# The stage before the first scan is built anew: dt weights multiplied out, Softplus in one function, loads and queues reordered

### What is the reference?

```python
x = layernorm(x + attn(x)); x = layernorm(x + ffn(x))      # ffn: 8 dense experts, silu(x@wg) * (x@wu) @ wd
# attn: x + mamba(layernorm(x)), then a second layernorm and a relu FFN
xi, z = split(x @ in_proj_w.T)
xc = silu(causal_depthwise_conv(xi, conv_w, 4 taps) + conv_b)      # 256 channels
dt, B, C = split(xc @ x_proj_w.T)                                   # 8, 16, 16 columns
dt = softplus(dt @ dt_proj_w.T + dt_proj_b);  A = -exp(A_log)
h_t = exp(dt*A) * h_(t-1) + dt * B_t * xc;    y_t = sum_n h_t C_t   # 16 states n
y = (y + D*xc) * silu(z);  return y @ out_proj_w.T
```

### What was edited?

- dt_proj and the dt rows of x_proj are multiplied on the chip into `wdt` (256x256, f32) while the first loads run; dt then comes from `xc` by four f32 products, without x_proj and its split.
- Softplus is one ScalarE function, with a table load ahead of it and one behind; the VectorE part is gone.
- The input weights are loaded in two halves, the taps as one row broadcast by the DMA in two parts, experts 3 to 5 and the tail weights in another order.
- `u` of chunk 0 is made on GpSimd; the diagonals of D move from VectorE to ScalarE, the raw copies of B and C from ScalarE to VectorE, the split of expert 1 behind the first scans, that of expert 2 to ScalarE; GpSimd's splits 1 and 2 and the bias sum lie between its products.

```diff
+            load_x(0)
+            sp.dma_start(win_sb[:, 0:DI], win[:, 0:DI]).then_inc(win_loaded, DMA)
+            load_x(1)
             sp.dma_start(xproj_sb[:, :, :], xproj.rearrange("(t p) n -> p t n", p=P)).then_inc(xproj_loaded, DMA)
-            sp.dma_start(dtw[:, :], dtproj).then_inc(dtw_loaded, DMA)
+            sp.dma_start(win_sb[:, DI:2 * DI], win[:, DI:2 * DI]).then_inc(winz_loaded, DMA)
             for e in range(STAGE_RING):
                 load_expert(e)
             store_bc(0)
             for q in range(1, B_RING):
                 load_b(0, q)
-            for e in range(STAGE_RING, 6):
-                load_expert(e)
             sp.dma_start(wout_sb[:, :, :], wout.rearrange("(t p) n -> p t n", p=P)).then_inc(tailw_loaded, DMA)
             sp.dma_start(w1_sb[:, :], w1).then_inc(tailw_loaded, DMA)
             sp.dma_start(w2_sb[:, :, :], w2.rearrange("(k p) n -> p k n", p=P)).then_inc(tailw_loaded, DMA)
             for q in range(B_RING, NQ):
                 load_b(0, q)
+            for e in range(STAGE_RING, 6):
+                load_expert(e)
...
-            def dt_proj(c):
-
-                pe.wait_ge(bc_ready, c + 1)
-                pe.wait_ge(dtw_split, 2)
-                since(pe, xc_ready, NT * NCH * c)
+            def fold_dt():
+
+                pe.wait_ge(rank_loaded, DMA)
                 for t in range(NT):
-                    mm(ps_dt[c][:, tile(t)], dtw_hi[:, blk(t)], bc[:, c, :], start=True, stop=False)
-                    last = mm(ps_dt[c][:, tile(t)], dtw_lo[:, blk(t)], bc[:, c, :], start=False, stop=True)
-                last.then_inc(dt_done, 1)
+                    last = mm(ps_m[:, tile(t)], rank_sb[:, blk(t)], rank_sb[:, DI:2 * DI], start=True, stop=True)
+                last.then_inc(wdt_done, 1)
+
+            def dt_proj(c, k):
+
+                pe.wait_ge(xc_ready, NT * c + k + 1)
+                if k == 0:
+                    pe.wait_ge(wdt_ready, 1)
+                for t in range(NT):
+                    last = mm(ps_dt[c][:, tile(t)], wdt[:, k, blk(t)], xc[:, c, tile(k)], start=(k == 0 and t == 0),
+                              stop=(k == NT - 1 and t == NT - 1))
+                if k == NT - 1:
+                    last.then_inc(dt_done, 1)
...
-            wake(22, ps_b)
+            wake(16, ps_y)
+            fold_dt()
+            wake(1, ps_y)
             turn1(0)
-            wake(6, ps_b)
+            wake(3, ps_y)
             front(0)
+            dt_proj(0, 0)
             turn1(1)
+            dt_proj(0, 1)
             x_proj(0)
-            dt_proj(0)
...
             def softplus(c):
 
+                nc.scalar.preload_act_table_set("softplus")
                 act.wait_ge(dt_done, c + 1)
-                since(act, dt_ready, c)
                 for t in range(NT):
-                    fn(sp_exp[:, tile(t)], ps_dt[c][:, tile(t)], ACT.Abs, bias=col("dt_b", t)).then_inc(sp_abs, 1)
-                act.wait_ge(sp_abs, NT * (c + 1))
-                fn(sp_exp, sp_exp, ACT.Exp, scale=-1.0).then_inc(sp_exped, 1)
-
-            def relu_dt():
-
-                for t in range(NT):
-                    fn(sp_relu[:, tile(t)], ps_dt[1][:, tile(t)], ACT.Relu, bias=col("dt_b", t)).then_inc(sp_relued[1], 1)
-
-            def log1p(c):
-                nc.scalar.preload_act_table_set("natural_log")
-                act.wait_ge(sp_exped, c + 1)
-                fn(sp_log, sp_exp, ACT.Ln, bias=1.0).then_inc(sp_logged, 1)
+                    fn(dt[:, c, tile(t)], ps_dt[c][:, tile(t)], ACT.Softplus, bias=col("dt_b", t)).then_inc(dt_ready, 1)
                 nc.scalar.preload_act_table_set("exp_and_others")
...
+            def take_wdt():
+                act.wait_ge(wdt_done, 1)
+                fn(wdt[:, :, :].rearrange("p t n -> p (t n)"), ps_m[:, :], ACT.Copy).then_inc(wdt_ready, 1)
+
+            def diag(t):
+                act.wait_ge(ident_made, 1)
+                fn(diag_d[:, t, :], ident[:, :], ACT.Copy, scale=col("D", t)).then_inc(diag_made, 1)
...
+            act.dma_start(rank_sb[:, :], rank_w).then_inc(rank_loaded, DMA)
+            act.dma_start(taps[:, 0:2, :].rearrange("p k d -> p (k d)"),
+                          conv_rows[:, 0:2 * DI].to_broadcast([P, 2 * DI])).then_inc(taps_loaded[0], DMA)
+            act.dma_start(taps[:, 2:4, :].rearrange("p k d -> p (k d)"),
+                          conv_rows[:, 2 * DI:4 * DI].to_broadcast([P, 2 * DI])).then_inc(taps_loaded[1], DMA)
             act.dma_start(par[:, :], packed).then_inc(par_loaded, DMA)
-            act.dma_start(conv_sb, conv_rows).then_inc(conv_loaded, DMA)
             act.dma_start(b2_rows[:, :], ffn_b2).then_inc(b2_loaded, DMA)
+            nc.scalar.preload_act_table_set("exp_and_others")
+            act.wait_ge(par_loaded, DMA)
+            lo, hi = PACK["A_log"]
+            fn(a_neg[:, :, :].rearrange("p t n -> p (t n)"), par[:, lo:hi], ACT.Exp).then_inc(a_exp, 1)
             nc.scalar.preload_act_table_set("silu_and_others")
             evac1(0)
+            take_wdt()
+            for t in range(NT):
+                diag(t)
             for t in range(NT):
                 silu_x(0, t)
-            nc.scalar.preload_act_table_set("exp_and_others")
-            lo, hi = PACK["A_log"]
-            fn(a_neg[:, :, :].rearrange("p t n -> p (t n)"), par[:, lo:hi], ACT.Exp).then_inc(a_exp, 1)
-            take_bc(0)
             softplus(0)
-            copy_b()
-            log1p(0)
             for n in range(NS):
                 exps(0, n)
+                if n == 0:
+                    copy_b()
+                if n == 5:
+                    split_hi(2)
                 if n == 9:
                     nc.scalar.preload_act_table_set("silu_and_others")
                     for t in range(NT):
...
+                since(dve, bc_stored, DMA * c)
+                nc.vector.tensor_copy(bc_raw[:, :], ps_m[0:BC, 0:L]).then_inc(bc_rows, 1)
...
             scale_taps()
             norm1(1)
+            dve.wait_ge(a_exp, 1)
+            ts(a_neg[:, :, :], a_neg[:, :, :], -1.0, None, ALU.mult).then_inc(a_made, 1)
             norm1_end(1)
-            split_dtw()
             split_hi(0)
             evac1(1)
-            split_hi(1)
-            dve.wait_ge(par_loaded, DMA)
-            dve.wait_ge(ident_made, 1)
-            for t in range(NT):
-                ts(diag_d[:, t, :], ident[:, :], col("D", t), None, ALU.mult).then_inc(diag_made, 1)
             split_bc(0)
-            split_hi(2)
-            dve.wait_ge(a_exp, 1)
-            ts(a_neg[:, :, :], a_neg[:, :, :], -1.0, None, ALU.mult).then_inc(a_made, 1)
-            relu_dt(0)
-            lost(0)
-            add_lost(0)
-            softplus(0)
-            dt_x(0)
             dbx()
             for q in range(NQ):
                 scans(0, q)
                 reads(0, q)
+                if q == 0:
+                    split_hi(1)
                 if q == 3:
                     split_bc(1)
...
             rsqrt(0, 1)
-            add_bias()
-            for e in range(3):
-                split_lo(e)
+            split_lo(0)
+            dt_x(0)
             for n in range(1, NS):
                 dbx(0, n)
+                if n == 4:
+                    add_bias()
+                if n in (6, 10):
+                    split_lo((n - 2) // 4)
...
-    half = np.concatenate([xp[rank:], xp[:rank]], axis=0)
+    half = xp[rank:]
     gap = np.zeros_like(xp, shape=(64 - len(half), xp.shape[1]))
-    no_bc = np.zeros_like(dtw, shape=(len(half) - rank, dtw.shape[1]))
-    no_gap = np.zeros_like(dtw, shape=(64 - len(half), dtw.shape[1]))
     shared = {
         "packed": np.concatenate([parts[k] for k in PACK], axis=1),
-        "conv_rows": np.broadcast_to(np.asarray(L0_attn_conv_w).reshape(-1, TAPS).T.reshape(1, -1), (P, TAPS * 2 * P)),
+        "conv_rows": np.asarray(L0_attn_conv_w).reshape(-1, TAPS).T.reshape(1, -1),
         "win": np.asarray(L0_attn_in_proj_w).T,
         "xproj": np.concatenate([half, gap, half], axis=0).T,
-        "dtproj": np.concatenate([no_bc, dtw, no_gap, no_bc, dtw], axis=0),
+        "rank_w": np.concatenate([xp[:rank], dtw], axis=1),
```

More of the change, by code:

```diff
@@ L66, in placed, with build @@
         yield name, [int(n) for n in numbers]
-def build(nc, x, packed, conv_rows, win, xproj, dtproj, wout, w1, w2, ffn_b2, wg, wu, wd, bc_dram, out):
+def build(nc, x, packed, conv_rows, win, xproj, rank_w, wout, w1, w2, ffn_b2, wg, wu, wd, bc_dram, out):
     NCH, L, DM = x.shape
@@ L80, in build @@
     XP = xproj.shape[1]
+    RANK = rank_w.shape[0]
     LO = 64
@@ L104, in build @@
         xproj_sb = sb("xproj_sb", [P, NT, XP])
-        dtw = sb("dtw", [XP, DI])
-        dtw_hi = sb("dtw_hi", [XP, DI], F32R)
-        dtw_lo = sb("dtw_lo", [XP, DI], F32R)
+        wdt = sb("wdt", [P, NT, DI])
+        bc_raw = sb("bc_raw", [BC, L])
         wout_sb = sb("wout_sb", [P, NT, DM])
@@ L133, in build @@
         u = sb("u", [P, NCH, WIDE])
-        bc_raw = dtw[0:BC, :]
```

(95 more changed lines are left out.)

### What did one profiled run look like?

The page is one execution under the profiler, slowest core; times in us unless marked ns, Lnnn a source line. Parts: engine busy times, 40 slices in busy tenths (PEclk is TensorE's granted clock), DMA queues, the critical chain, the costliest instruction groups (busy, mean ns, idle before and its releaser), DMA issues.

```text
span 211.7 us, 2585 instructions; the slowest of 8 cores (208.5 to 211.7 us)
## 1 busy us (share of the span) xinstructions
PE 163.7 (77%) x846; PEld 132.0 (62%) x846; DVE 165.1 (78%) x221; ACT 86.7 (41%) x163; POOL 110.6 (52%) x77
## 2 busy tenths in 40 slices
PE   8691985587548999468487693939799899999990
PEld 5461862243213688368266492737689799999990
DVE  2579699999999668999999999994804857555733
ACT  2131899905930299424111010522145454445430
POOL 2165489997780068887689657690742501000001
PEclk9888598868885788678755687676888888889998
DMA  5940399596393001201831000000000000000000
GB/s 78 304 170 0 64 210 352 114 251 192 67 214 116 0 0 53 79 21 38 274 86 50 0 3 0 0 0 0 0 3 0 2 3 0 25 5 0 0 3 25
DMA packets 12946, 14.82 MB, mean 70 GB/s; under 512 B 1373, under 2 KB 7557, under 8 KB 12933
## 3 DMA queue, kind: packets, MB, share of 16 engines
q1 hardware_dynamic: 12501, 14.04, 24.3%
q10 hardware_dynamic: 432, 0.61, 1.7%
HBM read 14.33 MB, written 0.33 MB: 69 GB/s over the span
## 4 chain that ended last, share of the span: by engine, by line
DVE 35%; issue 28%; PE 22%; DMA 7%; POOL 4%; ACT 2%; DVEq 1%; POOLq 0%; SPq 0%
DVE h L854 12%; DVE hc L878 8%; DMA b_rep<-bc_dram 4%; PE ps_y L416 4%; DMA win_sb<-win 3%; POOL w L1095 3%; DVE hc L897 3%; PE ps_u L356 3%; DVE xn L777 2%; PE ps_m L501 2%; PE ps_m L342 2%; DVE hm L970 1%; DVE hc L893 1%; DVE diag_d L1003 1%; PE ps_c L454 1%
## 5 line engine op out<-in xcount | busy, mean ns | idle before, releaser
L854 DVE TENSOR_TENSOR_SCAN h<-dA,w 128x512 f32<-128x512 f32 x32 | 59.0, 1870 | 0.1
L1095 POOL TENSOR_TENSOR w<-u,b_rep 128x512 f32<-128x512 f32 x31 | 55.4, 1814 | 6.2 <-DVE u L840 5.0
L690 ACT ACTIVATE sg<-ps_g 128x512 f32<-128x512 f32 x32 | 19.1, 597 | 60.0 <-PE ps_g L473 52.6
L1082 POOL TENSOR_TENSOR rstd<-ve,minus_half 128x2 f32<-128x2 f32 x8 | 6.5, 807 | 68.2 <-DVE ve L772 68.2
L970 DVE TENSOR_TENSOR hm<-sg,ps_u 128x512 f32<-128x512 f32 x32 | 21.8, 681 | 20.8 <-PE ps_u L473 13.7
L416 PE MATMUL ps_y<-hc,ident 128*128 128x512 f32 x32 | 22.5, 848 | 14.7 <-DVE hc L878 14.7
L646 ACT ACTIVATE dA<-dt,a_neg 128x255 f32<-128x255 f32 x64 | 26.0, 495 | 14.2 <-DVE dt L836 12.3
L469 PE MATMUL ps_g<-x_hi,w_lo 128*128 128x256 f32 x64 | 24.3, 380 | 5.8 <-DVE hm L970 5.8
L1120 POOL TENSOR_TENSOR w_lo<-w_stage,w_hi 128x1024 fp32r<-128x1024 f32 x8 | 22.3, 2804 | 4.8 <-DVE w_hi L951 3.7
L416 PEld LDWEIGHTS ps_y<-hc,ident 128*128 128x128 f32 x32 | 7.5, 259 | 24.0 <-DVE hc L878 21.0
L469 PEld LDWEIGHTS ps_g<-x_hi,w_lo 128*128 128x128 f32 x64 | 14.8, 231 | 9.3 <-issue 8.9
(11 more groups left out here) (162 smaller groups left out, 347.3 us busy)
## 6 DMA issues: line engine op xcount, KB each, us to landing
b_rep<-bc_dram SPq DMA_DIRECT2D x15, 256.0 KB, 5.8
w_stage<-wg SPq DMA_DIRECT2D x8, 256.0 KB, 7.0
w_stage<-wu SPq DMA_DIRECT2D x8, 256.0 KB, 8.3
w_down<-wd SPq DMA_DIRECT2D x8, 256.0 KB, 5.6
c_rep<-bc_dram SPq DMA_DIRECT2D x8, 256.0 KB, 5.6
hc<-conv_rows ACTq DMA_DIRECT2D x1, 512.0 KB, 7.0
w_sb<-w SPq DMA_DIRECT2D x2, 256.0 KB, 8.5
xf<-x SPq DMA_DIRECT2D x2, 128.0 KB, 5.2
```

What stands on the lines that cost most here:

```text
L690: fn(sg[:, p % 2, :], ps_g[p % 2][:, :], ACT.Silu).then_inc(silu_ready, 1)
L854: nc.vector.tensor_tensor_scan(h[:, g % H_RING, :], dA[:, g % DA_RING, :, :].rearrange("p t l -> p (t l)"), w[:, g % W_RING, :], 0.0, ALU. ...
L1095: tt(both(w[:, g % W_RING, :]), both(u[:, c, :]), twice(b_rep[:, q % B_RING, tile(n % 2)]), ALU.mult).then_inc(w_ready, 1)
```

### What were the times without the change?

| quantity | value |
|---|---|
| time, median of 3 runs | 215.03 us (207.91 to 215.99) |
| profiled execution, span of the slowest core | 211.7 us |
| spans of the eight cores | 208.5 to 211.7 us |
| VectorE busy | 165.1 us (78%) |
| TensorE busy | 163.7 us (77%) |
| GpSimd busy | 110.6 us (52%) |
| ScalarE busy | 86.7 us (41%) |
| mean granted TensorE clock of that core | 0.780 |

### What was predicted before the run?

VectorE bounds the scans; the first scan comes 7 us earlier, the convolution perhaps 0.5 us sooner, less 2.1 and 0.8 us given back and a little slowing: net about 5 us from 208 to 212, so 204.5 us, range 199 to 210.

### What happened to the run time?

Slower: a run takes 2.3% more time than it did.

The changed kernel is slower: the ratio to the kernel before is 1.0229, with a 95% interval of 1.0185 to 1.0273. Whether the loss is above 2% is left open by that interval. Undisturbed executions took 212.8 us, against 207.9 to 208.1 us before.

A forecast was written before the change was run, and what follows sets the result against it.

The forecast's parts named there:

- the way to the first scan: Chunk 0, from the convolution's last product to the first scan: 13.5 us before, 6.4 us after, first scan near 20.8 us.
- The eight instructions for dt: Behind the convolution: eight matrix instructions for dt at 0.34 us each, 2.7 us of the remaining 6.4 us.
- the halved load of the input weights: Ahead of the convolution: loading the input weights in halves may start it 0.5 us sooner.
- given back in the scans: Costs set against the gain: expert 1's split inside the scans, 2.1 us, and raw copies of B and C, about 0.8 us.
- GpSimd's extra splits slow VectorE a little: A further cost set against the gain: GpSimd's extra splits slow VectorE; no size given.
- VectorE as the bound: Chunk 0's sixteen scans: VectorE busy nearly without a break, so an earlier first scan moves the whole later program.
- the way to the other side: Late loads of B after the first pair, or GpSimd's splits and additions, delay scans: about 210 us; no chance of its own.

The follow-up runs named there:

- second trace of the kernel before: The kernel before, unchanged, traced again for a higher TensorE clock: 40.33 to 40.37 us from first scan to last product with C; six higher-clock cores spanned 203.8 to 205.7 us.

### Why was the prediction wrong?

The kernel became slower, by a ratio of 1.023, because work of GpSimd (the lower halves of the splits of experts 1 and 2, and the sum of bias and residual) was moved among the scans of chunk 0, where VectorE and GpSimd hold each other up. The gauge is the stretch from the first scan of chunk 0 to the end of its last product with C, 40.35 us before and 48.7 us after the change, as a mean of the eight cores. With this work put back ahead of the scans, together with the VectorE and ScalarE halves of the same splits and nothing else, the stretch fell from 48.7 to 43.4 us, and the median span of cores at the higher clock from 208.9 to 204.0 us, below the 204.7 us of the kernel before. With rows 2 to 7 of B loaded early in both cases (input weights in their place, so that no core waits for them), the same step is 47.27 against 41.50 us: 5.8 us for the moved work. With GpSimd's new order alone in the kernel before, and the loads of experts 3 to 5 moved back as it needs, the stretch grew from 40.3 to 44.5 us on every core.

Point by point, as means of the eight cores:

- **Forecast: behind the last product of the convolution the way to the first scan shrinks from 13.5 to about 6.4 us.** Right in kind, and too careful in size: it is 5.2 us on every core, 10.2 us less than the 15.4 us in the second trace of the kernel before. The folded weights, Softplus in one function and the diagonals on ScalarE took their work off this path. The eight instructions for dt were priced at 0.34 us each, from a convolution that ran partly at the lower TensorE clock; they took 1.7 us together, not 2.7.
- **Forecast: the halved load of the input weights starts the convolution 0.5 us sooner.** Wrong, by 4.5 us. It starts 4.0 us later, at 12.6 us, since the forecast gave no time to where the parameters went in ScalarE's queue. They are 23 KB; issued first, they landed 2.6 us later; issued behind the low-rank weights and 512 KB of taps, 8.2 us later. With this load alone put first, the convolution started at 8.7 us, the first scan came at 20.6 us, and the median span was 205.6 us, 3.3 us less. This is the second cause. Of the 4.0 us, 1.5 us are the exponential of `A_log` and a table load, which the change put between the landing of the parameters and the scaling of `xnT`; no run moved these alone.
- **Not forecast: the convolution takes 6.1 us instead of 3.7 us.** TensorE stood idle ahead of it for 3.3 to 7.0 us by core (0.2 to 1.6 us before), and the granted clock was 0.5, which is 1.2 GHz, for its first part: its products follow each other every 0.43 us, and every 0.22 us once the clock is back at 1.0 (2.4 GHz), as throughout in the second trace of the kernel before. No run tested this by itself. With the parameters first, the first part of the convolution still ran at 0.5 and it took 6.7 us, part of it a wait for the second half of the taps. So the head is 10.2 us shorter behind the convolution, 2.4 us longer in it and 4.0 us longer ahead of it, which gives the 3.9 us that were measured.
- **Forecast: given back in the scans are 2.1 us for a split on VectorE, 0.8 us for raw copies, and "GpSimd's extra splits slow VectorE a little".** This is the step that failed worst. The stretch grew by 8.4 us instead of 2.9, and the moved work is 5.8 us of it. The forecast took VectorE as the bound and gave GpSimd's moved work no number; a busy share of 52% over the whole program does not show that GpSimd has hardly a pause in this stretch (1.25 us between its fifteen products on most cores of the kernel before). While both run, a scan of 1.23 us takes 2.2 us, and two scans with their two products 4.4 us. Three pieces of GpSimd work that take 6.1 us alone (1.41 and twice 2.34) and a split of 0.69 us on VectorE then cost 5.8 us. They are paid in longer instructions: with the rows of B early, VectorE was idle for 1.27 us of the stretch with the moved work and without it, but its sixteen scans took 34.7 us against 30.7 us, and the cast 1.76 us. The Trainium skill, "SBUF — State Buffer", section "Who interferes with whom", states that a VectorE instruction with two SBUF inputs contends with a GpSimd instruction that reads SBUF, and its summary for kernel authors adds that the second of the two to issue is blocked until the first finishes. This trace agrees: the scans are stretched, and the products with C, whose one operand lies in PSUM, keep to 1.25 us for two.
- **Forecast, as the way to the other side: rows of B land late, or GpSimd's splits make the scans wait; then the time stays at about 210 us.** Both bore on it, but the size was not worked out, and the time was 212.8 us; a slower kernel had a chance of 0.06. The rows of B cost 1.5 us on average: GpSimd waits 1.5 to 4.1 us by core for a store of 1.5 us and a load of 3.2 to 5.7 us behind it, which the longer head of the kernel before had hidden (at most 0.2 us of wait in its second trace).
- **Not forecast:** VectorE waits 1.17 us for the second product, since ScalarE's copy of the second row of B now waits for VectorE's first product and no longer goes ahead of it. With splits ahead and rows early this was all that was left of the longer stretch, 41.50 against 40.35 us.

The sum, with the six cores of the kernel before at the higher clock: -3.8 us in the head, +8.4 us in the scans and -0.8 us behind them is +3.8 us, against +3.7 us between the mean spans in the two traces (208.5 and 204.7 us). Of the part behind the scans, 0.3 us lies ahead of the first scan of chunk 1. From there to the end it was 126.0 to 126.1 us on those six cores, and after the change 125.8 to 126.1 us on six cores and 124.2 and 124.3 us on two; why these two were shorter is open.

### What carries over to other kernels?

Before work is moved to an engine with idle time, ask when that time is and which engine it holds up: where scans on VectorE ran beside GpSimd's products, as here, a job cost most of its length (5.8 us for 6.8 us of work); the gap where both waited (5.9 us of GpSimd ahead of its first operation for the scans) took the same work for 0.3 us. When a long chain is shortened, list what it hid: each load that had landed in its shadow, here the rows of B and the parameters, becomes the next wait; here the place of a small load in its queue counted for more than its size. Look too at what TensorE does before the first stage that waits for it: here a longer pause put the convolution at the lower clock.

### What did the runs show of the hardware?

- Stretches set by VectorE and GpSimd repeat to 0.04 us on eight cores, at TensorE clocks of 0.79 as of 0.91 (40.33 to 40.37 us). Where a DRAM round trip is in them they spread by 2 to 3 us (47.9 to 50.0, 41.8 to 44.8 us), and the slowest core sets the time.
- Work on GpSimd is paid by single-input VectorE instructions too: a cast of 128x1024 took 2.60 us beside a split and 0.69 us alone, two diagonals of 128x128 2.58 and 0.47 us. The Trainium skill, "SBUF — State Buffer", section "Who interferes with whom", lists casts and tensor_scalar among those that can take the shared port; these numbers agree.
- A load of 23 KB took 2.6 us from issue to landing at the front of its queue and 8.2 us behind three others, as means of eight cores.
- The same sixteen products of the convolution took 3.69 us at a granted clock of 1.0, and 5.3 to 6.7 us where it was 0.5 at their beginning. Ahead of the longer ones TensorE had stood idle for 3.3 to 7.0 us, ahead of the shorter ones for 0.2 to 1.6 us.
- A change of ScalarE's table cost the 1.28 us of the load alone (changed kernel, core 3): the exponential of `A_log` ended at 10.72 us, the load ran from 10.73 to 12.01 us, and the next function began at 12.03 us.
